# Causal mask as six rows of the stacked queries and keys and four 32x32 triangles, in place of one 128x128 mask matmul per head

## The chip, the cores and the metric

One Trainium2 chip, one core of it. The metric is the device time of one execution in microseconds (us); "before" is the median of three runs. Engines are named as in the profile: PE is TensorE (PEld its weight loads), DVE VectorE, ACT ScalarE, POOL GpSimd, SP SyncE, which here issues nearly all transfers.

## The reference, cut to what matters

A small transformer with 16 sequences of 256 tokens of width 128: causal attention with 16 heads of width 8, a mixture of eight experts, a second attention without a mask, and the same experts again, each with a layer norm ahead and a residual. Only the first attention has the mask:

```python
scores = jnp.einsum('bhqd,bhkd->bhqk', q, k) * scale
mask = jnp.triu(jnp.full((t, t), NEG, jnp.float32), k=1)
attn = jax.nn.softmax(scores + mask, axis=-1)
out = jnp.einsum('bhqk,bhkd->bhqd', attn, v)
```

## The kernel before

**Stages.** The first attention (layer object `LA`, `causal=True`), expert stage 0, the second attention (`LB`), expert stage 1. The program is unrolled, and each engine has its own list of instructions in an order written out by hand; engines meet through semaphores alone (`after(eng, sem, value)` waits).

**The attention pipeline.** `pipeline` (line 825) runs steps j = 0 to 19; in step j five batches are in work at once: projection of batch j, stacking of j-1, scores and row maxima of j-2 (`S_`), transposed scores, exponentials and weighted values of j-3 (`T_`), output of j-4 (`O_`). Each engine's part of a step is one function (`pe_step`, `act_step`, `dve_step`, `pool_step`, `sp_step`), a loop over the 16 heads with the other work hung on given heads.

**Stacked queries and keys.** Queries and keys are split into three bfloat16 terms. SP writes the terms to memory in HBM (`sp_terms`, lines 787 to 793) and reads them back (`sp_stack`, line 803) so that the six products of terms lie on 48 partitions (`ROWS`), for eight heads each in partitions 0 to 47 and 64 to 111 of `qst` and `kst`. Three copies of both rotate over the batches (`RING`). Two more rows, 48 and 49, hold the negated row maximum for the transposed scores: the maximum, as two terms, in `qst` (`max_rows`, lines 814 and 817), and -1 in `kst`, set once by POOL (line 1730).

**Scores and maxima, per head h in `pe_step`.** PE writes the scores of 128 queries into `psS[h % 2]`: queries 0 to 127 against keys 0 to 127 (128 columns), queries 128 to 255 against all keys (256 columns), line 346, from one half of the partitions (`r64`). Between these it writes the transposed scores of the batch one step further on into `psT[1 - par]`, line 354, with the two rows of the maximum, from the other half (`m64`). Then one matmul over the whole array adds the mask to the two diagonal 128x128 blocks of `psS`: line 373, identity as weights, `trib` (0 on and below the diagonal, -3e38 above) as 256 columns. Its end raises `S`; DVE then takes the row maxima (line 658) and raises `mx`. Scores of head h wait for the maximum of head h-2, as `psS` has two buffers. The transposed scores get no mask: after the exponential (ACT, line 540) POOL sets what lies above the diagonal to zero (line 774).

**What follows the mask on PE,** by head: 1 transposes of the maxima (line 333, eight columns at partition 0), then weighted values (312); 2 transposes of the input (263); 4 and 11 transposes of the output (319); 5, 9 and 13 weighted values (312: four heads at once, 32 columns each, on four quarters of the output partitions); 6 and, after the values, 13 another transpose (324); 8 and 14 the output projection (328); 12 the values' projection (413); at 0, 3, 7, 10 and 15 the scores of the next head (346). The query and key projection (270) comes after the values of head 5.

**DVE beside the maxima:** `low_max` (620) after heads 2 and 10, `normalise` (628, 630) after 5 and 12, the subtractions of the split (614) after 11 and 14, `vp` (690) after 13, `residual` (638) after 9 and 15, `mxu` (646) ahead of heads 0 and 8.

**SP's order.** At the start: part of x, weights and biases, the rest of x, the constants (`cst`, line 1708); then its steps; then `sp_ffn(0)`, which as soon as the routing has told the experts issues their weights for two tiles (lines 1397 and 1400), waits for the scattered tokens and loads them (1407). The first expert matmul is line 1331.

Of the kernel before, what the change touches and what calls it, by code (L numbers as in the profile page):

```python
# [3 lines left out]

# [3 lines left out]
F32 = mybir.dt.float32  # L8
# [6 lines left out]
P = 128  # L15
B, T, D = 16, 256, 128
H, HD = 16, 8
NBLK = B * T // P
TERMS = 6
ROWS = TERMS * HD  # L20
E, HID = 8, 512
HB = HID // P
G = 2
# [6 lines left out]
EARLY = 2 * SIZE[0] - E + 1  # L30
MIXED = OWN - EARLY
CST_DESC, CST_TILE, CST_HEAD, CST_TRIU = 0, E, E + TILES, E + TILES + P
CST_COLS = CST_TRIU + P
FETCH = 3
EPS = 1e-5
NEG = -3.0e38
MINUS_ONES = struct.unpack("<f", bytes([0x80, 0xBF, 0x80, 0xBF]))[0]
DEPTH_SCALE = float(12.0 ** -0.5)
PCH = 23

# [1 line left out]
RING = 3  # L42
# [24 lines left out]
def build(nc, A, out):  # L67
    with ExitStack() as ctx:
# [6 lines left out]
        def sem(name):  # L75
            return ctx.enter_context(nc.semaphore(name))
# [43 lines left out]
        st = sb("st", [P, 4])  # L120
# [61 lines left out]
        s_xlast = sem("s_xlast")  # L182
        s_lnA = sem("s_lnA")
        s_const = sem("s_const")
        s_const_dve = sem("s_const_dve")
        s_chain = sem("s_chain")
        s_ln = [sem("s_ln0"), sem("s_ln1"), sem("s_ln2"), sem("s_ln3")]
# [34 lines left out]
        def layer(tag, causal):  # L222
            L = Layer()
            L.tag, L.causal = tag, causal
            L.s = {n: sem(f"{tag}_{n}") for n in SEMS}
            L.w_in = sb(f"w_in{tag}", [P, 4, D])
            L.w_perm = sb(f"w_perm{tag}", [P, 2, D])
            L.b_in, L.b_perm = b_in, b_perm
            L.b_wide = sb(f"b_wide{tag}", [P, 2, D])
            L.b_col = sb(f"b_col{tag}", [P, 2])  # L230

            L.pe_hook = L.act_hook = L.dve_hook = L.pool_hook = L.sp_hook = None
            return L

# [55 lines left out]
        def pe_step(pe, L, j, c, P_, V_, S_, T_, O_):  # L290
# [44 lines left out]

            for h in range(H):
                par, t = h % 2, h // 2
                r64 = slice(64 * par, 64 * par + ROWS)
                m64 = slice(64 * (1 - par), 64 * (1 - par) + ROWS + 2)
                def scores(half):  # L340

                    ps, q_, k_ = psS[par], qst[rS], kst[rS]
# [14 lines left out]
                if S_:  # L357
                    if h == 0:
                        after(pe, s["stack"], 64 * (bS + 1))
                    after(pe, s["mx"], 16 * bS + h - 1)  # L360
                    last_s = scores(0)
                if T_:
# [7 lines left out]
                    last_t = scores_t(1)  # L370
                    last_t.then_inc(s["ST"], 1)
                if S_ and L.causal:
                    last_s = nc.tensor.matmul(psS[par][:, 0:3 * P].rearrange("p (a k) -> p a k", a=3)[:, 0:3:2, :],  # L373
                                              identb[:], trib[:].unsqueeze(1).to_broadcast([P, 2, P]),
                                              start=False, stop=True, skip_group_check=True)
                if S_:
                    last_s.then_inc(s["S"], 1)
                if T_ and h in (5, 9, 13):
# [428 lines left out]
        def sp_step(sp, L, j, c, P_, V_, S_, T_, O_):  # L807
            s = L.s
            bS, bT = j - 2, j - 3

            def max_rows(b, u, r):
                after(sp, s["m2"], 2 * b + u + 1)
                after(sp, s["mrow"], 32 * (2 * b + u))
                sp.dma_start(scr_m[u], mrow[:]).then_inc(s["mscr"], 16)
                after(sp, s["mscr"], 16 * (2 * b + u + 1))
                for par in range(2):
                    sp.dma_start(qst[r][64 * par + ROWS:64 * par + ROWS + 2, 4 * u:4 * u + 4, :],
                                 scr_m[u, 4 * par:4 * par + 4].rearrange("t k q -> k t q")).then_inc(s["mrow"], 16)

            def beside(point):  # L820
                if L.sp_hook:
                    L.sp_hook(sp, j, point)

            stack = 0 <= j - 1 < B
            if stack:
                for o in range(2):
                    sp_terms(sp, L, j - 1, o)
            beside(0)
            if T_:
                max_rows(bT, 1, (c - 3) % 3)  # L830
            if stack:
                for o in range(2):
                    sp_stack(sp, L, j - 1, o)
            beside(1)
            if S_:
                max_rows(bS, 0, (c - 2) % 3)
            beside(2)
            beside(3)
# [584 lines left out]
        def load_layer(sp, L, weights, biases):  # L1423
            for i, (w, b) in enumerate(zip(weights, biases)):
# [3 lines left out]
                sp.dma_start(L.b_in[0:1, i, :] if i < 2 else L.b_wide[:, i - 2, :],  # L1428
                             row_ if i < 2 else row_.to_broadcast([P, D])).then_inc(done, 16)

        def sp_ffn(sp, l):
            def dispatched(g):

# [269 lines left out]
        def _(sp):  # L1703
# [2 lines left out]
            sp.dma_start(x[:, 4:HALF, :], x_dram[:, 4:HALF, :]).then_inc(s_xrest, 16)  # L1706
            sp.dma_start(x[:, HALF:, :], x_dram[:, HALF:, :]).then_inc(s_xlast, 16)
            sp.dma_start(cst[:], A["const"]).then_inc(s_cst, 16)
            pipeline(sp_step, sp, LA)
            sp_ffn(sp, 0)  # L1710
            pipeline(sp_step, sp, LB, 2)
            sp_ffn(sp, 1)
# [6 lines left out]
        def _(pool):  # L1719
# [4 lines left out]
                                    pattern=[[-1, P]], channel_multiplier=1).then_inc(s_const, 1)  # L1724
            nc.gpsimd.affine_select(out=trib[:], in_=trib[:], compare_op=ALU.is_ge, fill=NEG, base=0,
                                    pattern=[[-1, P]], channel_multiplier=1).then_inc(s_const, 1)
            for r in range(RING):
                if r == 0:
                    nc.gpsimd.memset(zero[:], 0.0).then_inc(s_zero, 1)
                ins = nc.gpsimd.memset(kst[r][:].rearrange("p t q -> p (t q)").bitcast(F32), MINUS_ONES)  # L1730
            pipeline(pool_step, pool, LA)
            pool_ffn(pool, 0)
            pool.wait_ge(s_half, 2)
# [53 lines left out]
def constants():  # L1787
# [5 lines left out]
    p = np.arange(P)  # L1793
    c[:, CST_HEAD:CST_HEAD + P] = p[:, None] // HD == p[None, :] // HD
    c[:, CST_TRIU:CST_TRIU + P] = p[:, None] < p[None, :]
    return c


# [26 lines left out]
```

## Time and profile before

| what | value |
|---|---|
| median of 3 runs | 1270.0 us (1263.23 to 1278.34) |
| the profiled execution | 1276.22 us, span 1274.3 us |
| mean granted clock of PE | 0.871 |
| PE busy | 1072.8 us (84%) |
| DVE / ACT / POOL busy | 758.8 / 582.7 / 540.8 us |

Rows of groups give: line, engine, operation, out<-in, shapes, count | busy us, mean ns | idle before. Rows of the order of time give: start, length, engine, line, operation, and in brackets the idle time before it with what ended it. An instruction's length holds its passage through the array, so on PE the distance between starts tells more than the lengths. `x4` means four merged instructions.

### The profile page before, as it was taken

The numbers are of one execution on the slowest core, as the hardware profiler recorded it, in microseconds if no ns is written. First come the engines' busy times: TensorE is split into PE (matmuls) and PEld (weight loads), VectorE is DVE, ScalarE is ACT, GpSimd is POOL, SyncE is SP. The second block draws the span as 40 slices with busy tenths as digits, with TensorE's granted clock in tenths as the row PEclk, the third lists the DMA queues.
The fourth block names the chain that finished last, engine by engine and source line by source line (L and its number), as shares of the span: only waits on it lengthen the run. The fifth ranks groups of instructions, "written<-read, shape, count | busy, mean of one in ns | idle before, by whom it ended". The sixth has DMA issues, their size and how long they took to land.

```text
span 1274.3 us, 29010 instructions
## 1 busy us (share of the span) xinstructions
PE 1072.8 (84%) x9198; PEld 732.6 (57%) x9198; DVE 758.8 (60%) x2336; ACT 582.7 (46%) x1257; POOL 540.8 (42%) x1010
## 2 busy tenths in 40 slices
PE   3989999878799899987788889998867898999930
PEld 1444555443388799986333344443522787999930
DVE  5687778866564233556666878888574542334422
ACT  2466777534422233233456668887545322223210
POOL 2234444326804401544866636455536045014335
PEclk9998999876679999998577879998756799999975
DMA  6355444722238688876332323333202386888742
GB/s 157 84 134 143 103 103 119 192 68 52 72 106 244 204 242 244 255 210 174 75 97 67 81 77 78 95 84 77 51 21 78 90 235 210 247 242 245 239 133 67
DMA packets 201721, 175.04 MB, mean 137 GB/s; under 512 B 19812, under 2 KB 160616, under 8 KB 201576
## 3 DMA queue, kind: packets, MB, share of 16 engines
q1 hardware_dynamic: 193384, 156.41, 44.8%
q0 software_dynamic: 8192, 16.79, 4.4%
q8 instruction: 79, 1.29, 0.4%
q14 instruction: 66, 0.54, 0.1%
HBM read 122.99 MB, written 50.14 MB: 136 GB/s over the span
## 4 chain that ended last, share of the span: by engine, by line
PE 51%; DVE 13%; issue 8%; POOL 5%; another core or an unknown queue 2%; DMA 2%; ACT 1%; SPq 0%; ACTq 0%; DVEq 0%; POOLq 0%
PE psS L1331 9%; PE psT L1338 8%; PE psO L312 6%; PE psO L1354 5%; PE psS L346 5%; PE psN L1354 4%; POOL xg L1222 3%; DVE mx L658 3%; PE psT L354 2%; PE psM L270 2%; PE psN L319 2%; PE psO L953 1%; PE psM L1319 1%; PE psN L328 1%
## 5 line engine op out<-in xcount | busy, mean ns | idle before, releaser
L658 DVE TENSOR_REDUCE mx<-psS 128x3 f32<-128x384 f32 (+1 forms) x512 | 312.1, 618 | 140.4 <-PE psS L346 61.4
L346 PE MATMUL psS<-kst,qst 48*128 48x256 bf16 (+1 forms) x1024 | 207.3, 292 | 59.2 <-DVE mx L658 43.2
L545 ACT ACTIVATE pT<-psT,scb 128x512 f32<-128x512 f32 x256 | 194.4, 778 | 75.3 <-PE psT L354 54.6
L1387 DVE TENSOR_TENSOR hT<-sg,psT 128x512 f32<-128x512 f32 x142 | 97.4, 686 | 203.4 <-PE psT L1338 83.1
L354 PE MATMUL psT<-qst,kst 50*128 50x256 bf16 (+1 forms) x1024 | 200.9, 289 | 6.9 <-ACT pT L545 4.6
L1222 POOL DMA_INDIRECT xg<-xn,slot x128 | 123.8, 967 | 169.3 <-DVE ysb L1382 76.0
L1372 ACT ACTIVATE sg<-psS 128x512 f32<-128x512 f32 x142 | 84.8, 597 | 199.9 <-PE psS L1331 168.3
L774 POOL TENSOR_SCALAR_AFFINE_SELECT pT<-pT 128x256 f32<-128x256 f32 x256 | 104.3, 415 | 135.0 <-ACT pT L540 133.0
L346 PEld LDWEIGHTS psS<-kst,qst 48*128 48x128 bf16 x1024 | 68.0, 98 | 159.8 <-DVE mx L658 78.7
L312 PE MATMUL psO<-pT,vp 128*32 128x256 f32 (+1 forms) x2048 | 151.9, 424 | 5.8 <-POOL pT L774 5.8
L1331 PE MATMUL psS<-xTt,wgc 128*128 128x128 f32 x1136 | 154.0, 279 | 0.9 <-issue 0.8
L1338 PE MATMUL psT<-xTt,wuc 128*128 128x128 f32 x1136 | 152.9, 278 | 1.9 <-DMA wuc<-in_L_ffn_Wu 1.4
L540 ACT ACTIVATE pT<-psT 128x384 f32<-128x384 f32 x256 | 122.4, 490 | 56.4 <-PE psT L354 51.1
L1331 PEld LDWEIGHTS psS<-xTt,wgc 128*128 128x128 f32 x1136 | 141.9, 196 | 1.6 <-issue 1.4
L1338 PEld LDWEIGHTS psT<-xTt,wuc 128*128 128x128 f32 x1136 | 140.8, 195 | 2.7 <-DMA wuc<-in_L_ffn_Wu 1.8
L1235 POOL DMA_INDIRECT pT<-eo,slot x64 | 60.6, 947 | 182.0 <-DVE ysb L1382 109.9
L312 PEld LDWEIGHTS psO<-pT,vp 128*32 128x32 f32 x2048 | 60.0, 123 | 67.9 <-issue 37.0
L1364 ACT ACTIVATE xTt<-psM 128x128 f32<-128x128 f32 x142 | 39.2, 276 | 107.7 <-PE psM L1319 54.6
L1354 PE MATMUL psN<-wd,hT 128*128 x576 | 79.4, 281 | 6.5 <-issue 3.5
L1235 POOL DMA_INDIRECT xn<-eo,slot x64 | 60.9, 952 | 51.3 <-DMA eo<-ysb 33.8
L1354 PE MATMUL psO<-wd,hT 128*128 x560 | 76.7, 280 | 3.6 <-issue 3.2
L373 PE MATMUL psS<-trib,identb 128*128 128x256 bf16 x256 | 78.1, 305 | 0.0
(215 smaller groups left out, 1556.4 us busy)
## 6 DMA issues: line engine op xcount, KB each, us to landing
wgc<-in_L_ffn_Wg SPq DMA_DIRECT2D x142, 256.0 KB
wuc<-in_L_ffn_Wu SPq DMA_DIRECT2D x142, 256.0 KB
scr_part<-part SPq DMA_DIRECT2D x128, 128.0 KB, 2.1
qst<-scr_part SPq DMA_DIRECT2D x64, 192.0 KB
kst<-scr_part SPq DMA_DIRECT2D x64, 192.0 KB
xin<-xg SPq DMA_DIRECT2D x142, 64.0 KB
eo<-ysb SPq DMA_DIRECT2D x142, 64.0 KB
scr_part<-part SPq DMA_DIRECT2D x32, 192.0 KB, 1.9
```

The source lines that it names most:

```text
L312: last = nc.tensor.matmul(psO[q // 2][32 * i:32 * i + 32, o0 + dst[0]:o0 + dst[1]], vp[r][:, kb, h, :], pT[:, h % 8, src[0]:src[1]], start ...
L346: return nc.tensor.matmul(ps[:, c0:c0 + n], q_[r64, t, q0], k_[r64, t, 0:n], start=(half == 0), stop=True, skip_group_check=True)
L354: return nc.tensor.matmul(ps[:, c0:c0 + T - q0], k_[m64, t, half * P:half * P + P], q_[m64, t, q0:T], start=True, stop=True, skip_group_ch ...
L540: nc.scalar.activation(pT[:, g % 8, 0:cols], psT[g % 2][:, 0:cols], ACT.Exp, scale=float(HD) ** -0.5).then_inc(s["exp"], 1)
L545: nc.scalar.activation(pT[:, g % 8, 0:cols], psT[g % 2][:, 0:cols], ACT.Exp, scale=scb[r][:, 0, i:i + 1], bias=scb[r][:, 1, i:i + 1]).then ...
L658: nc.vector.tensor_reduce(mx3[:, u, 0:n, pos:pos + 1].rearrange("p a b -> p (a b)"), psS[h % 2][:, 0:kcols(L)].rearrange("p (a k) -> p a k ...
L774: nc.gpsimd.affine_select(out=d, in_=d, compare_op=ALU.is_ge, fill=0.0, base=0, pattern=[[0, 2], [1, P]], channel_multiplier=-1).then_inc( ...
L1222: nc.gpsimd.indirect_dma_start(xg, bass.IndirectOffsetOnAxis(ap=slot[g][:, i, k:k + 1], axis=0), xn[:, BASE[g] + k, :], None).then_inc(r_s ...
L1235: nc.gpsimd.indirect_dma_start(gathered(g, pair), None, eo[0:(OWN, TILES)[g] * P, :], bass.IndirectOffsetOnAxis(ap=slot[g][:, i, k:k + 1], ...
L1331: last = nc.tensor.matmul(psS[p][:, cols], wgc[n % FETCH][:, cols], xTt[n % FETCH][:], start=True, stop=True, skip_group_check=True)
L1338: last = nc.tensor.matmul(psT[p][:, cols], wuc[n % FETCH][:, cols], xTt[n % FETCH][:], start=True, stop=True, skip_group_check=True)
L1354: last = nc.tensor.matmul(psY[p][:, 0:P], hT[(n0 + k - 2) % FETCH][:, hb, :], wd[:, bass.ds(e + hb * P, P)], start=(hb == 0), stop=(hb == ...
```

## The change

Two things together make the mask. For blocks of 32 columns, six rows are added to the stack: row (a, i) of the queries is 1 for the queries of the 32-block i of half a and 0 elsewhere, and row (a, i) of the keys is -3e38 for the keys of half a in 32-blocks above i, and 0 elsewhere. Their product puts -3e38 on the blocks above the diagonal blocks of each half, in the scores and in the transposed scores as well (where POOL still sets them to zero later). The diagonal 32x32 blocks themselves get a triangle by four matmuls of 32x32 weights and 64 columns, each on its own quarter of rows and of output partitions. The stack then has 54 rows in the first attention and the maximum rows are 54 and 55; the second attention keeps 48.

The rows come by transfers from a wider constant array: 12 at the start (six rows of the queries, eight of the keys, for three copies and two halves), after the constants. When the last transposed scores of the first attention are done, SP writes -1 into rows 48 and 49 of the keys by six more transfers, ahead of `sp_ffn(0)`. PE waits for them (`s_rows`) ahead of head 0 of each step. POOL's fill of the keys with -1 goes.

```diff
+SUB = 32
+COARSE = 2 * (P // SUB - 1)
...
+            L.rows = ROWS + COARSE if causal else ROWS
...
-                r64 = slice(64 * par, 64 * par + ROWS)
-                m64 = slice(64 * (1 - par), 64 * (1 - par) + ROWS + 2)
+                r64 = slice(64 * par, 64 * par + L.rows)
+                m64 = slice(64 * (1 - par), 64 * (1 - par) + L.rows + 2)
...
                     if h == 0:
                         after(pe, s["stack"], 64 * (bS + 1))
+                        after(pe, s_rows, 16 * 4 * RING if L.causal else 16 * 6 * RING)
...
                 if S_ and L.causal:
-                    last_s = nc.tensor.matmul(psS[par][:, 0:3 * P].rearrange("p (a k) -> p a k", a=3)[:, 0:3:2, :],
-                                              identb[:], trib[:].unsqueeze(1).to_broadcast([P, 2, P]),
-                                              start=False, stop=True, skip_group_check=True)
+                    for i in range(P // SUB):
+                        sub = slice(SUB * i, SUB * i + SUB)
+                        diag = psS[par][sub, 0:3 * P].rearrange("p (a k) -> p a k", a=3)[:, 0:3:2, sub]
+                        last_s = nc.tensor.matmul(diag, identb[sub, sub],
+                                                  trib[sub, sub].unsqueeze(1).to_broadcast([SUB, 2, SUB]),
+                                                  start=False, stop=True, skip_group_check=True)
...
-                    sp.dma_start(qst[r][64 * par + ROWS:64 * par + ROWS + 2, 4 * u:4 * u + 4, :],
+                    sp.dma_start(qst[r][64 * par + L.rows:64 * par + L.rows + 2, 4 * u:4 * u + 4, :],
...
+        def load_rows(sp, st, row0, c0, lo, hi):
+            for r in range(RING):
+                for par in range(2):
+                    p0 = 64 * par + row0
+                    sp.dma_start(st[r][p0:p0 + hi - lo, :, :].bitcast(F32),
+                                 A["const"][lo:hi, c0:c0 + P].unsqueeze(1).to_broadcast([hi - lo, 8, P])
+                                 ).then_inc(s_rows, 16)
...
             sp.dma_start(cst[:], A["const"]).then_inc(s_cst, 16)
+            load_rows(sp, qst, ROWS, CST_MASK, 0, COARSE)
+            load_rows(sp, kst, ROWS, CST_MASK + P, 0, COARSE + 2)
             pipeline(sp_step, sp, LA)
+            sp.wait_ge(LA.s["ST"], 16 * B)
+            load_rows(sp, kst, ROWS, CST_MASK + P, COARSE, COARSE + 2)
             sp_ffn(sp, 0)
...
-            for r in range(RING):
-                if r == 0:
-                    nc.gpsimd.memset(zero[:], 0.0).then_inc(s_zero, 1)
-                ins = nc.gpsimd.memset(kst[r][:].rearrange("p t q -> p (t q)").bitcast(F32), MINUS_ONES)
+            nc.gpsimd.memset(zero[:], 0.0).then_inc(s_zero, 1)
```

## Rows read from the trace of the kernel before

**Rows 1.** The page: busy time of the engines; the mask matmul's group.

```profile
PE 1072.8 (84%) x9198; PEld 732.6 (57%) x9198; DVE 758.8 (60%) x2336; ACT 582.7 (46%) x1257; POOL 540.8 (42%) x1010
...
L373 PE MATMUL psS<-trib,identb 128*128 128x256 bf16 x256 | 78.1, 305 | 0.0
```

**Rows 2.** Windows, 103 to 220 us: length, busy times, clock, DMA share, GB/s.

```profile
103.00:220.00 117.00, 113.17 (x1257) 59.83 (x1257) 93.70 (x247) 82.14 (x199) 51.36 (x124) 1.00 0.45 108
```

**Rows 3.** Order of time on PE: masks of head 0, two steps.

```profile
147.31 0.28 PE L373 MATMUL psS<-trib,identb 128*128 128x256 bf16 x1
148.05 0.23 PE L346 MATMUL psS<-kst,qst 48*128 48x128 bf16 x1 [0.46 <-DVE mx L658]
...
163.18 0.28 PE L373 MATMUL psS<-trib,identb 128*128 128x256 bf16 x1
```

**Rows 4.** Waits, 103 to 220 us: total us, times, longest.

```profile
DVE mx L658 <- PE psS L373: 20.4, 30, 1.3
PEld psS L373 <- issue: 18.6, 118, 0.2
```

**Rows 5.** Order of time on DVE: maxima of heads 6, 10, 15.

```profile
154.63 1.15 DVE L658 TENSOR_REDUCE mx<-psS 128x3 f32<-128x384 f32 x2 [1.29 <-PE psS L373]
...
158.22 0.56 DVE L658 TENSOR_REDUCE mx<-psS 128x3 f32<-128x384 f32 x1 [0.84 <-PE psS L373]
...
163.32 0.55 DVE L658 TENSOR_REDUCE mx<-psS 128x3 f32<-128x384 f32 x1
```

**Rows 6.** Order of time on PE: three masks and what follows each.

```profile
140.44 0.28 PE L373 MATMUL psS<-trib,identb 128*128 128x256 bf16 x1
140.65 0.86 PE L312 MATMUL psO<-pT,vp 128*32 128x256 f32 x16
...
142.03 0.28 PE L373 MATMUL psS<-trib,identb 128*128 128x256 bf16 x1
142.24 0.23 PE L346 MATMUL psS<-kst,qst 48*128 48x128 bf16 x1
142.25 0.28 PE L354 MATMUL psT<-qst,kst 50*128 50x256 bf16 x1
142.31 0.27 PE L346 MATMUL psS<-kst,qst 48*128 48x256 bf16 x1
142.37 0.22 PE L354 MATMUL psT<-qst,kst 50*128 50x128 bf16 x1
142.51 0.28 PE L373 MATMUL psS<-trib,identb 128*128 128x256 bf16 x1
142.63 0.27 PE L319 MATMUL psN<-ident,oT 128*128 128x128 f32 x1
```

**Rows 7.** The same, cut so that one, then four value matmuls have started.

```profile
140.65 0.40 PE L312 MATMUL psO<-pT,vp 128*32 128x256 f32 x1
...
140.65 0.42 PE L312 MATMUL psO<-pT,vp 128*32 128x256 f32 x4
```

**Rows 8.** Order of time on PE, first batch: a mask and the next scores.

```profile
31.36 0.40 PE L373 MATMUL psS<-trib,identb 128*128 128x256 bf16 x1
31.68 0.50 PE L346 MATMUL psS<-kst,qst 48*128 48x128 bf16 x2
```

**Rows 9.** Order of time at the start: SP's transfers, the first scores.

```profile
6.32 5.82 SPq L1708 DMA_DIRECT2D cst<-in_const  x1
...
17.08 0.33 SPq L787 DMA_DIRECT2D scr_part<-part  x1
...
28.25 0.48 PE L346 MATMUL psS<-kst,qst 48*128 48x128 bf16 x2 [7.39 <-DMA kst<-scr_part]
```

**Rows 10.** Order of time at the hand-over to the experts.

```profile
331.74 0.40 SPq L1400 DMA_DIRECT2D wuc<-in_L_ffn_Wu  x1
...
345.42 0.50 PE L354 MATMUL psT<-qst,kst 50*128 50x256 bf16 x2
...
363.73 1.94 PE L1331 MATMUL psS<-xTt,wgc 128*128 128x128 f32 x8
```

More of the change, by code:

```diff
@@ L1 @@
 import math
-import struct
 from contextlib import ExitStack
@@ L32 @@
 CST_DESC, CST_TILE, CST_HEAD, CST_TRIU = 0, E, E + TILES, E + TILES + P
-CST_COLS = CST_TRIU + P
+CST_MASK = CST_TRIU + P
+CST_COLS = CST_MASK + T
 FETCH = 3
@@ L36 @@
 NEG = -3.0e38
-MINUS_ONES = struct.unpack("<f", bytes([0x80, 0xBF, 0x80, 0xBF]))[0]
 DEPTH_SCALE = float(12.0 ** -0.5)
@@ L184, in build @@
         s_const = sem("s_const")
+        s_rows = sem("s_rows")
         s_const_dve = sem("s_const_dve")
@@ L1795, in constants @@
     c[:, CST_TRIU:CST_TRIU + P] = p[:, None] < p[None, :]
+    t = np.arange(T)
+    rows = np.zeros((2, COARSE + 2, T), np.float32)
+    for i in range(COARSE):
+        a, sub = i // (COARSE // 2), i % (COARSE // 2)
+        rows[0, i] = t // SUB == a * (P // SUB) + sub
+        rows[1, i] = np.where((t // P == a) & (t % P // SUB > sub), NEG, 0.0)
+    rows[1, COARSE:] = -1.0
+    bits = (rows.view(np.uint32) >> 16).astype(np.uint16).view(np.float32)
+    c[0:COARSE + 2, CST_MASK:CST_MASK + T] = bits.transpose(1, 0, 2).reshape(COARSE + 2, T)
     return c
```

## The prediction

> **What bounds the kernel now.** I read the busy table first, then the clock by stretches, the waits of the stretch in which the change acts, and last the order of time of single heads. TensorE (PE) is the busiest engine, and the mask matmul alone is 78.1 us of records for 256 heads, with a mean of 305 ns [rows 1]. These records overlap others and are no price. The mask belongs to the first attention layer, whose heads run from 28 to 345 us [rows 9, 10]. In its steady part, 103 to 220 us, PE is busy 113.17 of 117 us at a granted clock of 1.00, that is 2.4 GHz, and VectorE (DVE) 93.70 [rows 2]. One step of 16 heads, counted from the first mask of a step to the first of the next, takes 163.18 - 147.31 = 15.87 us [rows 3]; seven of the sixteen steps with a mask look like that, to within 0.4 us.
>
> Neither engine bounds a whole step. In this stretch DVE's row maximum waited 30 times for a mask, 20.4 us in all [rows 4], about four times a step. From the mask of head 10 on, DVE paces: its maximum starts at 158.22 after a wait for the mask, and DVE then stays almost unbroken until the maximum of head 15 at 163.32 [rows 5]. Ahead of the second head PE itself waits 0.46 us for DVE [rows 3]. From there to head 10, PE paces, except at heads 2 and 6, where the way through DVE is about as long or longer (the maximum of head 6 at 154.63, after a gap of 1.29 us [rows 5], releases the scores of head 8).
>
> So two things count: how long the mask holds PE, and how soon after the scores the mask is done.
>
> **What one mask costs before.** A mask at 142.03 is followed by 64-row score matmuls at 142.24: 0.21 us. One at 140.44 is followed by the 32-column matmuls of the values at 140.65: 0.21 again. One at 142.51 is followed by full-array transposes at 142.63: only 0.12 [rows 6]. Two matmuls on one half of the rows show the stream: 128 columns take 142.31 - 142.24 = 0.07, 256 columns 142.37 - 142.25 = 0.12, so 128 columns are 0.05 and 256 are 0.10. The mask's 256 columns thus leave 0.11 us for emptying the array where the next tile has another shape, and 0.02 where it has the same. Ahead of the mask the last score matmul (142.37) to the mask (142.51) is 0.14: 0.05 of stream and 0.09 of emptying; the weight load of the mask waited for "issue" at every one of 118 heads, 18.6 us in all [rows 4, 6].
>
> **What one mask costs after.** The coarse rows ride in the score matmuls: they make 54 rows out of 48 and still 56 of 64 in the transposed ones. Columns and instructions stay. A 48-row form of 256 columns is 0.27 long beside 0.28 of a 50-row one [rows 6], so I price six more rows at nothing, with 0.01 a matmul as the bound, and that overlapped. The full-array mask goes, and four pairs of weight load and matmul of 64 columns come, on four separate 32x32 tiles. Each streams 0.025. No such form is in the trace. From below, the matmuls of the values use four separate column quarters of one bank: one alone spans 0.40, four of them 0.42, so they start 0.007 apart [rows 7]. From above, if each tile had to empty before the next, the spacing would be 0.025 + 0.11 = 0.135. I take 0.007, since that row is nearest: small tiles, separate quarters, one bank. The mask then takes 3 x 0.007 + 0.025 = 0.045 of stream and, as its shape now differs from all others, always 0.11 to empty: 0.16. The emptying ahead of it stays.
>
> Three kinds of head follow. Where the next is a score or value matmul, 0.21 becomes 0.16: -0.055. Where the next is a full-array matmul, 0.12 becomes 0.16: +0.04. Where DVE waits, the mask is done 0.10 - 0.045 = 0.055 earlier. By the code and the trace the steady step has on its path:
> - heads 1, 4 and 8, followed by full-array work: +0.04, +0.025 (0.13 before), +0.04
> - head 2 (+0.04) and head 3 (-0.055, and 0.02 of wait for head 2's maximum) together: -0.04
> - heads 5 and 9, followed by value matmuls: -0.055 each
> - heads 6, 10 and 14, where DVE waits: -0.055 each.
> Heads 0, 7, 11, 12, 13 and 15 lie beside a DVE path. The sum is 0.105 - 0.04 - 0.275 = -0.21 us a step, and -1.5 over seven steps. That is little, because seven of the 16 heads had no change of shape behind the mask, and now get one.
>
> The masks at the lower clock gain more. There the mask is 0.40 long and the next scores come 31.68 - 31.36 = 0.32 after it [rows 8]. The mean of 305 ns against 0.28 and 0.40 means about 49 such masks [rows 1, 6, 8], 22 of them in the first two batches, the others where routing sets the pace. Their stream halves in speed: 0.21 becomes 0.05 + 0.02, so 0.32 becomes about 0.19, -0.13 each. I put half of them on the path: -3.2 us.
>
> By the Trainium skill (TensorE: Matmul & The Clock Gate, Part 1, "Wait — 56ns, not 53.3ns?") matmul starts are never closer than about 25 ns however small they are. With that spacing the mask would hold PE 0.21, the steady step would lose 0.33 us, and the sum would come to about 1 us slower than before, as an estimate from that page. By that rule, the values' matmuls could not stand 0.007 apart on separate quarters as they do [rows 7], so I don't take it.
>
> **The start.** SP issues 12 more transfers ahead of its first step. It is free from 6.32 + 5.82 = 12.14, and the first store of split queries was issued at 17.08 [rows 9]. At 0.33 us (that issue's length) to half as much again, 12 take 4 to 6 us and end at 16.1 to 18.1. Their 336 KB also queue behind x and the larger constants, ahead of that store. What is late behind it is the stack, and so the first scores, which waited for it until 28.25 [rows 9]. I take +1 us; 0 if all hides, +6 if none does. POOL's three fills of the keys go; POOL then idles before its next work, so nothing is gained.
>
> **The hand-over.** SP now waits for the last transposed scores (345.42), and issues six small transfers (2 to 3 us) ahead of the expert weights, which before were all issued by 331.74 + 0.40. What is queued behind this wait is four weight loads of 256 KB and the first token loads. The weights now leave by about 351, and the first expert matmul starts at 363.73 [rows 10]. The 13 us between hide them: 0. If that cover failed, I would allow 3 us. In the second layer nothing but one satisfied wait is added.
>
> Sum: -1.5 - 3.2 + 1 = -3.7 us. The profiled execution took 1276.2 us (span 1274.3), which is 0.5% over the median of the three runs, 1270.0. So 1272.5 in its terms, -0.3%, and 1266 against the median. A measurement of this kernel can tell about 1% from no change; the forecast lies inside that.
>
> **The rivals.**
> 1. The four triangles run one after another, as they write one PSUM bank from four row groups. For it: in every row the two row halves that run together write different banks (psS and psT) [rows 6]. Against it: four column quarters share a bank without it [rows 7]. The price from the spacing on one row half, 0.07 for 128 columns, is 0.045 for 64. The mask then holds PE 0.27, full-array heads pay +0.15, score, value and DVE heads +0.06. Added up as above (head 6 then goes over PE, +0.085) a steady step loses 0.95 us: seven are 6.7, the masks at the lower clock (0.37 for 0.32, half of them) 1.2, the 95 heads of the other steps at full clock, half of them at 0.06, 3, the start 1. That is +12 us, 1282. At the upper bound of 0.135 a step loses 3.9 us, 16 steps 62, and 1332. It decides from a spacing of about 0.015, where a steady step gains nothing. The Trainium skill (TensorEngine Tiling (Array Packing), Gotcha 1: PSUM Pressure) states it as a rule: different row tiles can't access one bank at the same time. Its time is the one just given; no row before has such tiles.
> 2. Small tiles need no emptying. Then 0.09 ahead of the mask goes too, and behind it 0.02 stands for 0.11: a path head gains 0.13 to 0.22, a step 1.45, seven steps 10, the masks at the lower clock 6, the other heads 3, less 1 for the start: -18 us, 1252. Against it: each of the 118 heads waits there, and both other changes of shape pay 0.21 [rows 4, 6].
> 3. The steady stretch loses its full clock, as PE streams less (0.055 us a head). For it: the first batch runs at the lower clock beside waits [rows 8]. Against it: 103 to 220 us held 1.00 [rows 2]. At the lower clock a mask with its emptying alone goes from 0.16 to 0.19, other streams double; three such steps at 5 us more each (an estimate: a third of their PE time) would give +11 in all, 1281.
>
> **How the numbers follow.** Forecast 0.62, rival 1 0.17, rival 2 0.13, rival 3 or a bad start 0.08. The likeliest case alone reaches from 1260 to 1273 (more or fewer late masks on the path, a start of 0 to +6). The range, 1250 to 1287, takes in rival 2 and the cheap form of rival 1, and leaves out its upper bound. Faster by over 1% is rival 2 and 0.05 for late masks that all lie on the path: 0.18. Slower by over 1% is rival 1, whose cheap form is about at that bound and whose dear one far over it, less a third of it, and most of rival 3 or a bad start: 0.18. Within 1%: 0.64.
>
> **What would show it.** Four triangle matmuls starting 0.01 apart or less, the next matmul 0.16 after the first whatever it is, transposes included; the first mask 0.14 to 0.15 behind the last score matmul; steady steps of 15.6 to 15.8 us; DVE's wait for the mask some 2 us smaller; first scores near 29; first expert matmul still not waiting for weights. A spacing over 0.015, a lower clock after 103 us or first scores after 31 would make it wrong.

## The result and the profile after

| | median | runs | profiled execution |
|---|---|---|---|
| before | 1269.89 us (1262.38 to 1281.40) | 14 | 1276.22 us, clock 0.871 |
| after | 1281.22 us (1275.04 to 1293.41) | 14 | 1286.96 us, clock 0.860 |

The ratio is 1.010, with a 95% interval from 1.0067 to 1.0134: the change makes the kernel 1% slower. 1266 was forecast, with 0.18 on slower by more than 1%.

I read the profile after by the steps of the prediction: the mask, the step, the start and the hand-over, then the clock.

**The mask.** The order of time on PE, one step at full clock: the four triangles (line 380), what is right ahead of them, and what follows.

```profile
157.20 0.22 PE L357 MATMUL psT<-qst,kst 56*128 56x128 bf16 x1
157.35 0.21 PE L380 MATMUL psS<-trib,identb 32*32 32x64 bf16 x4
157.49 0.23 PE L349 MATMUL psS<-kst,qst 54*128 54x128 bf16 x1
...
157.76 0.21 PE L380 MATMUL psS<-trib,identb 32*32 32x64 bf16 x4
157.90 0.66 PE L322 MATMUL psN<-ident,oT 128*128 128x128 f32 x4
...
158.75 0.21 PE L380 MATMUL psS<-trib,identb 32*32 32x64 bf16 x4
158.89 0.86 PE L315 MATMUL psO<-pT,vp 128*32 128x256 f32 x16
...
162.24 0.21 PE L380 MATMUL psS<-trib,identb 32*32 32x64 bf16 x4
162.37 0.49 PE L331 MATMUL psN<-w_inA,onT 128*128 128x128 f32 x2
```

The view of line 380's instructions has their durations: the shortest, the median, the longest in ns.

```profile
L380 PE MATMUL psS<-trib,identb x1024: 197/198/232, 28.7 to 339.9; 32*32 32x64 bf16 x171
```

One triangle is 0.198 long and four together 0.21, so the four start some 0.01 us apart from first to last, 0.003 each. The next matmul starts 0.13 to 0.14 after the first triangle whatever it is: scores, values, transposes or projection. Against [rows 6] that is 0.07 less ahead of scores and values, 0.02 more ahead of full-array work. The emptying ahead of the mask stayed: 157.35 - 157.20 = 0.15 with the stream of the last scores in it, for 0.14 before. Rival 1 (triangles one after another) is out by this row alone, and so is rival 2 (no emptying).

By the Trainium skill (TensorE: Matmul & The Clock Gate, Part 3, The mechanism), matmuls on tiles of different row groups start about 4 ns apart; the 0.003 here agrees. The two rules weighed in the prediction, the 25 ns between starts and the row tiles that can't share a PSUM bank, don't hold for these four tiles, which share one bank in separate quarters of partitions.

**A second matmul behind the mask.** The order of time on PE and on its weight loads (PEld), after: projection behind triangles.

```profile
162.23 0.10 PEld L380 LDWEIGHTS psS<-trib,identb 32*32 32x32 bf16 x4 [0.15 <-issue]
162.37 0.30 PEld L331 LDWEIGHTS psN<-w_inA,onT 128*128 128x128 f32 x2
```

The same in the kernel before.

```profile
155.60 0.10 PEld L373 LDWEIGHTS psS<-trib,identb 128*128 128x128 bf16 x1 [0.15 <-issue]
155.60 0.31 PEld L328 LDWEIGHTS psN<-w_inA,onT 128*128 128x128 f32 x2
...
155.72 0.39 PE L328 MATMUL psN<-w_inA,onT 128*128 128x128 f32 x2
```

Before, the projection's first weight load starts together with the mask's and lies under its 256 columns; after, it starts only where the projection itself does, 0.14 behind the triangles. One projection is 0.28 long in both, so the second of the pair starts 0.39 - 0.28 = 0.11 after the first before, and 0.49 - 0.28 = 0.21 after it now. From mask to second projection 0.23 became 0.35: +0.12, where I priced +0.04. The Trainium skill (TensorEngine Tiling (Array Packing), Tiling Modes, Key Properties) says that a change of the tiling mode drains TensorE; these rows agree: the mask lies 0.15 behind the last scores, and the next matmul 0.13 to 0.14 behind the mask. That the second of the pair is late is another matter: run 5 shows the same 0.21 without any change of shape.

**The step, the start, the hand-over.** Windows of after: two neighbouring steps (135.06 to 169.48), and the whole first attention in three parts. Columns as in [rows 2].

```profile
28.28:119.22 90.94, 85.20 (x959) 42.18 (x959) 65.93 (x189) 47.61 (x111) 29.32 (x68) 0.87 0.47 115
119.22:219.72 100.50, 96.99 (x1325) 52.85 (x1321) 76.12 (x193) 68.14 (x163) 42.52 (x103) 0.93 0.42 100
219.72:361.00 141.28, 115.85 (x1253) 59.46 (x1250) 100.94 (x344) 65.42 (x151) 68.09 (x127) 0.71 0.34 93
135.06:153.64 18.58, 18.02 (x225) 9.45 (x221) 12.80 (x33) 11.58 (x28) 7.13 (x18) 0.82 0.37 89
153.64:169.48 15.84, 15.24 (x225) 8.50 (x221) 12.61 (x33) 11.24 (x28) 7.07 (x18) 1.00 0.47 104
```

The same three parts before, cut at the same scores.

```profile
28.25:115.26 87.01, 81.62 (x718) 38.43 (x719) 65.64 (x189) 47.46 (x111) 29.56 (x68) 0.94 0.51 120
115.26:210.52 95.26, 92.42 (x1033) 48.87 (x1032) 75.44 (x193) 67.41 (x163) 42.55 (x102) 1.00 0.45 105
210.52:345.60 135.08, 110.26 (x1010) 54.74 (x1010) 99.86 (x344) 65.35 (x151) 67.94 (x126) 0.77 0.39 105
```

At full clock a steady step takes 15.84 for the 15.87 of [rows 3]: a gain of 0.03 where 0.21 was forecast. But three of after's steps ran at 0.81 or 0.82 and took 18.4 to 18.6. DVE, ACT and POOL are as busy in such a step as in its neighbour; only PE's work is longer. A step at 0.82 has 18.58 x (1 - 0.82) x 2 = 6.7 us at the lower level, 1.2 GHz, and loses 18.58 - 15.84 = 2.74: about 0.4 us for each us at the lower level. All three parts lost time, 3.9, 5.2 and 6.2 us, and in all three the clock is lower than before. The layer ends 15.4 us later (361.0 for 345.6); the rest of this execution was 4.7 us shorter.

DVE's waits for the mask grew from 103 to 220 us, where 2 us less were forecast: 28.3 us for the 20.4 of [rows 4]. The growth lies in the steps at the lower clock: a step at full clock has 2.9 us of them (153.64 to 169.48), as before (147.31 to 163.18), and one at 0.82 has 5.4 (135.06 to 153.64).

```profile
DVE mx L665 <- PE psS L380: 28.3, 39, 2.2
PEld psS L380 <- issue: 19.0, 110, 0.3
```

The order of time at the start, for [rows 9]: 12 transfers at 0.34 each, and neither the store behind them nor the first scores are late.

```profile
12.40 2.07 SPq L1442 DMA_DIRECT2D qst<-in_const  x6
14.51 2.05 SPq L1442 DMA_DIRECT2D kst<-in_const  x6
16.95 0.35 SPq L794 DMA_DIRECT2D scr_part<-part  x1
...
28.28 0.47 PE L349 MATMUL psS<-kst,qst 54*128 54x128 bf16 x2 [7.55 <-issue]
```

And at the hand-over, for [rows 10].

```profile
360.84 0.50 PE L357 MATMUL psT<-qst,kst 56*128 56x256 bf16 x2
...
379.15 0.43 PE L1338 MATMUL psS<-xTt,wgc 128*128 128x128 f32 x1
```

From the last transposed scores to the first expert matmul it is 18.31 in both (363.73 - 345.42 before): the six transfers cost nothing.

### The profile page after: what moved, and what is told of

Its sections match the earlier page's. It is cut to its first block, busy times and chain, and to the rows that moved or that the text cites. A ratio compares the mean times of both kernels' runs of the same rounds, so it can differ in the third digit from the quotient of the medians.

```text
span 1285.0 us, 30561 instructions
## 1 busy us (share of the span) xinstructions
PE 1081.6 (84%) x9966; PEld 743.6 (58%) x9966; DVE 761.9 (59%) x2336; ACT 583.9 (45%) x1257; POOL 537.8 (42%) x1007
## 4 chain that ended last, share of the span: by engine, by line
PE 64%; DVE 14%; issue 9%; POOL 6%; DMA 2%; ACT 2%; another core or an unknown queue 1%; SPq 1%; DVEq 0%; ACTq 0%; POOLq 0%
PE psO L315 9%; PE psS L1338 9%; PE psT L1345 8%; PE psS L349 7%; PE psO L1361 5%; PE psN L1361 4%; DVE mx L665 4%; PE psM L273 3%; POOL xg L1229 3%; PE psT L357 3%; PE psN L322 3%; PE psS L380 2%; PE psO L960 2%; PE psN L331 1%
## 5 line engine op out<-in xcount | busy, mean ns | idle before, releaser
L349 PE MATMUL psS<-kst,qst 48*128 48x256 bf16 (+2 forms) x1024 | 210.0, 295 | 61.5 <-DVE mx L665 44.5
L357 PE MATMUL psT<-qst,kst 50*128 50x256 bf16 (+2 forms) x1024 | 202.7, 292 | 8.0 <-ACT pT L552 6.2
L315 PE MATMUL psO<-pT,vp 128*32 128x256 f32 (+1 forms) x2048 | 157.5, 437 | 6.0 <-POOL pT L781 6.0
L349 PEld LDWEIGHTS psS<-kst,qst 54*128 54x128 bf16 (+1 forms) x1024 | 68.5, 98 | 155.6 <-DVE mx L665 78.2
L1361 PEld LDWEIGHTS psN<-wd,hT 128*128 128x128 f32 x576 | 69.8, 191 | 13.5 <-issue 13.1
```

Of the source, the lines that this page charges most:

```text
L315: last = nc.tensor.matmul(psO[q // 2][32 * i:32 * i + 32, o0 + dst[0]:o0 + dst[1]], vp[r][:, kb, h, :], pT[:, h % 8, src[0]:src[1]], start ...
L349: return nc.tensor.matmul(ps[:, c0:c0 + n], q_[r64, t, q0], k_[r64, t, 0:n], start=(half == 0), stop=True, skip_group_check=True)
L357: return nc.tensor.matmul(ps[:, c0:c0 + T - q0], k_[m64, t, half * P:half * P + P], q_[m64, t, q0:T], start=True, stop=True, skip_group_ch ...
L1361: last = nc.tensor.matmul(psY[p][:, 0:P], hT[(n0 + k - 2) % FETCH][:, hb, :], wd[:, bass.ds(e + hb * P, P)], start=(hb == 0), stop=(hb == ...
```

## The experiments

Three theories stood at first. The clock theory: PE streams fewer columns and is granted the lower clock for longer. The triangle (later: shape) theory: the change of tile shape costs PE's time directly. The rows theory: the six rows, their transfers and waits cost it. The mean clock below is the mean of the granted clocks recorded for a kernel's runs, and "steady" is one of the six like steps in the middle of the layer, at full clock.

| kernel | ratio to before (95%) | mean clock | steady step, us |
|---|---|---|---|
| before | 1 | 0.878 | 15.88 |
| the change | 1.010 (1.0067 to 1.0134) | 0.863 | 15.84 |
| 1 full mask, rows kept | 0.9986 (0.9952 to 1.0019) | 0.880 | 15.88 |
| 2 triangles, no rows | 1.0177 (1.0097 to 1.0258) | 0.849 | 15.84 |
| 3 no triangles | 0.9899 (0.9829 to 0.9970) | 0.870 | 14.78 |
| 4 filler at head 0 | 1.0100 (1.0064 to 1.0136) | 0.866 | 15.84 |
| 5 full-array mask, 64 columns | 0.9998 (0.9957 to 1.0039) | 0.866 | 15.42 |
| 6 mixed masks | 1.0015 (0.9980 to 1.0049) | 0.875 | 15.60 |
| 7 filler at seven heads | 1.0118 (1.0052 to 1.0184) | 0.866 | 16.35 |
| 8 before, filler in two steps | 1.0020 (0.9987 to 1.0052) | 0.880 | 15.88 |
| 9 triangles and a full matmul | 1.0185 (1.0130 to 1.0239) | 0.882 | 17.48 |
| 10 mixed masks, both fillers | 0.9978 (0.9947 to 1.0010) | 0.883 | 15.60 |

**1. The rows kept, the full mask back** (from after; the fill is a tenth, as coarse rows and mask add up here).

```diff
-                    for i in range(P // SUB):
...
+                    last_s = nc.tensor.matmul(psS[par][:, 0:3 * P].rearrange("p (a k) -> p a k", a=3)[:, 0:3:2, :],
+                                              identb[:], trib[:].unsqueeze(1).to_broadcast([P, 2, P]),
...
-            nc.gpsimd.affine_select(out=trib[:], in_=trib[:], compare_op=ALU.is_ge, fill=NEG, base=0,
+            nc.gpsimd.affine_select(out=trib[:], in_=trib[:], compare_op=ALU.is_ge, fill=0.1 * NEG, base=0,
```

> Changed kernel with its coarse rows, transfers and waits, but one 128x128 mask matmul per head again in place of the four triangles (its values a tenth, so that the sums stay finite). Clock theory (fewer streamed columns on PE let the granted clock fall in the steady steps): as before, ratio 1.00 within 0.4%, granted clock 1.00 from 103 to 220 us, steady steps 15.8 to 15.9 us. Rows theory (the 54-row forms, the transfers or the wait for them cost): slower by about 1%, as the change. Triangle theory (four small tiles and their changes of shape cost): ratio 1.00.

1268.06 us, as before, with the clock as before. Rows, transfers and waits cost nothing that can be measured.

**2. Triangles without rows** (from before; only the full mask is replaced, so the maxima take in the blocks above the diagonal ones).

```diff
+                    for i in range(4):
+                        sub = slice(32 * i, 32 * i + 32)
+                        diag = psS[par][sub, 0:3 * P].rearrange("p (a k) -> p a k", a=3)[:, 0:3:2, sub]
...
```

> Kernel before with the four triangles in place of the mask matmul, and nothing else: no coarse rows, no transfers, POOL's fill stays; the maxima leave out the mask on the blocks above the diagonal ones. Clock theory: as the change, 1.005 to 1.015 of before, with lower-clock stretches in steady steps. Rows theory: 1.00 or a little less. Triangle theory: 1.01.

1293.61 us, clock 0.849, steady step 15.84. The triangles alone bring the loss. One part of the clock theory's expectation missed: no steady step ran at the lower clock (116.17 to 211.21 us held 1.00), and the lower clock lay ahead of and behind that stretch (0.88 and 0.64). That the loss is larger than the change's own isn't explained; the two intervals overlap.

**3. The change without its triangles** (the four matmuls left out, so the maxima take in the upper parts of the diagonal 32x32 blocks).

```diff
-                if S_ and L.causal:
-                    for i in range(P // SUB):
...
```

> Changed kernel without the triangles: the maxima leave out the mask inside the diagonal 32x32 blocks; nothing stands in their place. Clock theory: less work, yet no gain: 1.005 to 1.02 of before, at least three steady steps at the lower clock. Triangle theory: about 0.14 us of PE and the emptying ahead of it (0.09) go from 256 heads, of which about half are on the path: faster than before by 1% or more. Rows theory: slower than before by up to 1%, at full clock in the steady steps.

1261.29 us. The steady step is 14.78. The window of the six of them, at a clock of 1.00:

```profile
112.30:201.04 88.74, 80.61 (x940) 42.78 (x937) 73.94 (x193) 66.58 (x162) 49.25 (x103) 1.00 0.48 113
```

The clock theory's expectation missed, and the triangle theory's, faster by 1% or more, came. The fewest columns of all did not lower the clock in this stretch; the mean clock still fell, 0.870 for 0.878. Triangles and the emptying around them thus hold 15.84 - 14.78 = 1.06 us of a step, so there was time to win; and a rule "fewer columns, lower clock" is too simple, as the steps are shorter here too.

**4. Filler behind head 0** (from after: eight full-array matmuls of 128 columns a step into a bank that is free, their results unread).

```diff
+                if S_ and L.causal and h == 0:
+                    after(pe, s["oT"], 2 * bO + 1)
+                    for _ in range(8):
+                        nc.tensor.matmul(psO[0][:, 0:P], identb[:], identb[:],
+                                         start=True, stop=True, skip_group_check=True)
```

> Changed kernel with eight extra full-array matmuls of 128 columns behind the triangles of head 0 of each step, into a bank that is free there; PE waits for DVE at that place (about 0.6 us in the trace of the change), and nobody reads them. Clock theory: the lower-clock stretches in the steady steps (at 62, 137 and 171 us) go or get fewer, time 0.995 to 1.003 of before. Rows and triangle theories: added work, so 1.01 of before or more.

1281.80 us: no gain. In its profile no steady step ran at the lower clock, but the profiled execution is the fastest of its ten (1273.40 us, 0.875); the mean over the runs rose only to 0.866, and the last steps lost what they lose in the change. The expectation missed: columns added in one place did not make up for those taken at every head.

**5. The full-array mask, cut to 64 columns** (from before; most of the mask is left out, and no tile is small).

```diff
-                    last_s = nc.tensor.matmul(psS[par][:, 0:3 * P].rearrange("p (a k) -> p a k", a=3)[:, 0:3:2, :],
-                                              identb[:], trib[:].unsqueeze(1).to_broadcast([P, 2, P]),
+                    last_s = nc.tensor.matmul(psS[par][:, 0:3 * P].rearrange("p (a k) -> p a k", a=3)[:, 0:3:2, 0:32],
+                                              identb[:], trib[:, 0:32].unsqueeze(1).to_broadcast([P, 2, 32]),
```

> Kernel before with its one full-array mask matmul cut from 256 to 64 columns (the first 32 keys of each diagonal block); the maxima leave out the mask on the other keys. No rows, no small tiles. Clock theory (the loss of the change is time at the lower clock, which comes when PE streams fewer columns): the columns go as in the change, so more lower-clock time in the first layer than before, and 1.00 to 1.01. Shape theory (the loss comes from the 32x32 tiles: each full-array matmul behind them has its weight load in the open, 165 for 109 ns and 213 for 112 between starts): no change of shape, the mask 0.08 us shorter, 0.993 or less.

1275.52 us, ratio 0.9998. Windows of two neighbouring steps, of the layer's last part, and of the whole layer:

```profile
113.33:131.39 18.06, 17.30 (x173) 8.84 (x173) 12.78 (x33) 11.34 (x28) 7.23 (x17) 0.81 0.45 104
131.39:146.81 15.42, 14.66 (x173) 8.01 (x172) 12.60 (x33) 11.03 (x28) 7.16 (x17) 1.00 0.38 106
...
208.54:350.40 141.86, 115.36 (x1010) 57.54 (x1010) 101.30 (x344) 65.64 (x151) 68.02 (x126) 0.68 0.37 100
27.70:350.40 322.70, 284.40 (x2759) 145.29 (x2760) 243.02 (x724) 179.09 (x423) 140.42 (x296) 0.83 0.43 107
```

A step is 0.46 shorter at full clock, which over sixteen steps would be 7 us. It is given back: steps at 0.81 stand beside steps at 1.00, and the last part takes 141.86 at 0.68, for 135.08 at 0.77 before. This is the run that separates the theories: no small tiles and the same instructions, only 64 columns for 256, and nearly the lower clock of the change (0.866 and 0.863).

It also shows why the second projection is late. The order of time on PE and on its weight loads, 64-column mask and projection:

```profile
139.68 0.20 PE L373 MATMUL psS<-trib,identb 128*128 128x64 bf16 x1
139.74 0.38 PE L328 MATMUL psN<-w_inA,onT 128*128 128x128 f32 x1
...
139.67 0.10 PEld L373 LDWEIGHTS psS<-trib,identb 128*128 128x128 bf16 x1 [0.15 <-issue]
139.74 0.30 PEld L328 LDWEIGHTS psN<-w_inA,onT 128*128 128x128 f32 x2
```

The projection follows after 0.06, with no change of shape between; its pair is 0.49 long, as in after, so the second comes 0.21 after the first here too, and here too the first weight load starts only with the projection. The 0.21 in place of 0.11 thus goes with the short mask, not with the small tiles. From mask to second projection it is 0.27: 0.04 over before's 0.23. The other 0.08 of after's 0.35 come with the change of shape.

**6. Mixed masks** (from after: the full mask at seven heads followed by full-array work, triangles at the other nine, head 14 among them; fill as in 1).

```diff
+                if S_ and L.causal and h not in (1, 2, 4, 6, 8, 11, 12):
...
+                if S_ and L.causal and h in (1, 2, 4, 6, 8, 11, 12):
+                    last_s = nc.tensor.matmul(psS[par][:, 0:3 * P].rearrange("p (a k) -> p a k", a=3)[:, 0:3:2, :],
...
```

> Changed kernel, but heads 1, 2, 4, 6, 8, 11 and 12, behind which a full-array matmul follows, have one 128x128 mask matmul again (values a tenth), the other nine keep the triangles. Shape theory: the open weight loads go, the shorter mask stays where it pays: steady steps 15.3 to 15.7 us, 0.990 to 0.997 of before. Clock theory: nine heads still stream less, lower-clock time between before and the change, 0.998 to 1.007.

1274.51 us, step 15.60, clock 0.875: between before and the change in both. The step gains 0.28 over before, so the triangles at those seven heads cost the change 15.84 - 15.60 = 0.24 a step.

**7. Filler at the seven heads** (from after: two full-array matmuls of 128 columns behind the triangles, up to step 13).

```diff
+                if S_ and L.causal and j < 14 and h in (1, 2, 4, 6, 8, 11, 12):
+                    after(pe, s["oT"], 2 * bO + (1 if h < 5 else 2))
+                    for _ in range(2):
+                        nc.tensor.matmul(psO[0 if h < 5 else 1][:, 0:P], identb[:], identb[:],
...
```

> Changed kernel with two extra full-array matmuls of 128 columns behind the triangles of the same seven heads (steps up to 13), into a bank that is free there; nobody reads them. Clock theory: most of the lost columns are back, lower-clock time up to step 13 as before, 1.000 to 1.006. Shape theory: the weight loads hide behind the filler, but the filler itself holds PE by as much, 1.01 or more.

1288.89 us. The steady step is 0.51 longer, and the clock of the runs is 0.866 still. It came out where the shape theory put it. In its profile, the fastest of its four (1282.42 us), the six steady steps held 1.00 (118.61 to 216.69 us); the steps behind step 13 have no filler.

**8. The kernel before with filler in two steps** (56 matmuls of 128 columns at head 12 of steps 5 and 13).

```diff
+                if L.causal and j in (5, 13) and h == 12:
+                    for _ in range(56):
+                        nc.tensor.matmul(psO[1][:, 0:P], identb[:], identb[:],
...
```

> Kernel before with 56 extra full-array matmuls of 128 columns (3 us) at head 12 of steps 5 and 13, where PE waits 3 to 4 us for DVE's norm; they write a bank that is free there and nobody reads them. Clock theory: the lower-clock stretches that begin at 93 and 229 us before go or start later, steps 5, 6, 13 and 14 get shorter by 3 to 6 us in sum, 0.995 to 0.998. Shape theory, or the clock having nothing to do with what PE streams: no gain, 1.00 or a little more.

1276.11 us: no gain, so the expectation missed. In its profile steps 5, 6, 13 and 14 have no lower clock, but that execution is the fastest of its ten (1263.19 us, 0.888 for a mean of 0.880).

**9. Triangles, and a full-array matmul of 256 columns behind them at every head** (from after; its weights are zero, so it adds nothing).

```diff
...
+                    last_s = nc.tensor.matmul(psS[par][:, 0:3 * P].rearrange("p (a k) -> p a k", a=3)[:, 0:3:2, :],
+                                              zero[:].bitcast(BF16)[:, 0:P],
+                                              identb[:].unsqueeze(1).to_broadcast([P, 2, P]),
...
```

> Changed kernel with one more full-array matmul of 256 columns behind the four triangles of each head (zeros as weights, so it adds nothing), ahead of the signal to DVE: the columns of the old mask are back, the triangles stay. Clock theory: the mean granted clock goes back from about 0.863 to 0.875 or more, and the first layer has no more lower-clock time than before (about 55 us up to its last scores), though every head now does more; each head pays 0.1 to 0.25 us, about half on the path, so 1.01 to 1.02. If the columns don't matter for the clock: clock 0.863 or less, and 1.02 or more.

1299.54 us at a clock of 0.882. With all shape changes of the change kept and before's columns added, the clock is back, in the three parts of the layer too:

```profile
28.02:125.88 97.86, 94.42 (x1039) 46.88 (x1039) 66.57 (x189) 48.33 (x111) 29.24 (x68) 0.93 0.45 108
125.88:230.75 104.87, 103.82 (x1417) 57.85 (x1416) 76.25 (x193) 69.31 (x163) 42.74 (x102) 1.00 0.39 95
230.75:371.60 140.85, 118.43 (x1330) 61.48 (x1330) 100.09 (x343) 65.23 (x151) 67.22 (x125) 0.79 0.35 93
```

Added up as (1 - clock) x 2 x length, the layer has 73 us at the lower level, before has 73, and the change 120. The last part takes 140.85 with a matmul more at each head, for 141.28 in the change: there the higher clock pays for the added work. The kernel as a whole is the slower for it, as its steady step is 1.64 longer. The four triangles are thus not what lowers the clock; giving back the 256 columns at every head restores it.

**10. Mixed masks with the fillers of 4 and 8** (from 6).

```diff
+                if S_ and L.causal and h == 0:
...
+                if L.causal and j in (5, 13) and h == 12:
...
```

> The mixed kernel (triangles only where a score or value matmul follows) with both fillers: eight full-array matmuls of 128 columns behind head 0 of each step, and 56 at head 12 of steps 5 and 13, all in PE's waits for DVE. Clock theory: steady steps 15.6 us at full clock (15.88 before), no lower clock in steps 5, 6, 13 and 14: 4 to 6 us faster than before, 0.994 to 0.998. If fillers don't hold the clock: 1.000 or more.

1272.41 us, 0.9978 (0.9947 to 1.0010): the clock is 0.883 and the step 15.60, but this can't be told from before. No version tried that masks in full beats both kernels.

**11 and 12. Change and before once more,** for a second profile of each.

> The changed kernel, a second profile. Clock theory: steady steps of 15.84 us wherever the clock is full, 18 to 19 where it is lower, not in the same steps as in the first profile; the last transposed scores of the layer later than in the second profile of before, by about as much as the extra lower-clock time explains (0.3 to 0.4 us for each us of it).

> The kernel before, a second profile, for comparison: steady steps of 15.87 us, at most one of them at the lower clock.

1280.67 and 1274.65 us. Windows of the second profile of the change: the layer's middle and last parts, and step 13.

```profile
112.64:207.67 95.03, 91.54 (x1325) 51.08 (x1321) 75.74 (x193) 67.47 (x163) 42.25 (x103) 1.00 0.45 106
207.67:351.30 143.63, 119.53 (x1254) 60.76 (x1250) 101.14 (x344) 65.82 (x151) 67.96 (x127) 0.68 0.35 91
207.67:231.43 23.76, 20.94 (x224) 10.30 (x221) 19.84 (x78) 11.87 (x28) 7.21 (x18) 0.68 0.61 166
```

And of the second profile of before, the last part and step 13.

```profile
209.25:345.60 136.35, 110.11 (x1011) 54.38 (x1010) 100.39 (x344) 65.31 (x151) 67.72 (x126) 0.77 0.38 104
209.25:230.79 21.54, 17.49 (x174) 8.59 (x174) 19.40 (x78) 11.66 (x28) 7.09 (x17) 0.89 0.67 183
```

Here all six steps from 7 to 12 held 1.00, and the loss (143.63 for 136.35) lies from step 13 on, where routing interrupts PE. Where the lower clock falls moves from one execution to the next; that there is more of it does not. The price expected missed: added up as in 9, the last part has 92 us at the lower level in the change and 63 in before, and is 7.28 longer, about 0.25 us for each us, where 0.3 to 0.4 was expected.

## Why the prediction was wrong

| step of the prediction | forecast | measured |
|---|---|---|
| spacing of the triangles | 0.007 us | 0.003 |
| first triangle to next matmul | 0.16 | 0.14 |
| lower-clock mask to next scores | 0.19 | 0.18 |
| mask followed by a full-array pair | +0.04 | +0.12 (projection) |
| steady step at full clock | -0.21 | -0.03 |
| start, hand-over | +1, 0 | 0, 0 |
| clock from 103 to 220 us | 1.00, as before | 0.91 and 0.98 (two profiles) |
| lower-clock masks | -3.2 us | -0.8 in the first step; the rest outweighed by more lower clock |

The row on the clock answers to [rows 2] by this window of after. The time from a lower-clock mask to the next scores, 31.41 - 31.23, answers to [rows 8] by the order of time in the first batch.

```profile
103.00:220.00 117.00, 113.49 (x1522) 61.66 (x1514) 86.38 (x217) 78.29 (x186) 48.52 (x118) 0.91 0.42 98
```

```profile
31.23 0.24 PE L380 MATMUL psS<-trib,identb 32*32 32x64 bf16 x4
31.41 0.50 PE L349 MATMUL psS<-kst,qst 54*128 54x128 bf16 x2
```

The first step took 15.7 us in both profiles of before and 14.9 in both of the change, near what half of its 16 masks at 0.13 would give. The prediction took that batch for one at the lower clock by the length of its masks, 0.40; the granted clock reads 1.00 there (28.25 to 43.94 before), so what slows those masks isn't shown by it.

**The step that failed is the clock.** The sum took the granted clock as it was, and only rival 3 moved it. I held against that rival that 103 to 220 us had kept 1.00 [rows 2]. That is the clock of a kernel whose mask streams 256 columns a head; it doesn't tell how far that kernel was from losing it. A lower clock after 103 us was among the signs that would make the prediction wrong, and it came. Rival 3's mechanism is the one that came, but it had 0.08 together with a bad start. That its price, 1281, met the median is luck: it put three steady steps at 5 us each, where in one profile two of the six lost 2.7 each and in the other none did. Its place was half right: the steady stretch lost its clock in one profile and kept it in the other, while the steps around the routing, which it didn't name, lost in both. Rival 1's 1282 lies as near and is out by its spacing. What the runs show: with 256 columns at every head the mean clock is 0.878 to 0.882 (before, 1, 9), with triangles or without; with 64 columns it is 0.849 to 0.866 (the change, 2, 5, and also 4 and 7 with filler in some places), and with the full mask at seven heads 0.875 (6). From 0.878 to 0.863 is, by (1 - clock) x 2 x span, some 310 and 352 us at the lower level: 42 us more. At the 0.4 of the steady steps that is, as an estimate, up to 17 us, against 11.3 measured.

At a like clock the change isn't slower: its three runs at 0.867 to 0.869 took 1275.04 to 1276.78 us, and the three of before at 0.867 to 0.869, recorded beside runs 5 to 10, took 1276.61 to 1282.95.

**The term that was mis-sized** is the head followed by full-array work. I counted the first matmul behind the mask and not the second, whose weight load had lain under the mask's 256 columns. Split as in run 6, my -0.21 was +0.09 for its seven heads and -0.30 for the other nine. Measured, the seven cost 0.24 a step, and the nine gain 0.28, about as forecast. With it right, the sum would have been -0.03 x 7 = -0.2 us in place of -1.5: the forecast would still have been "no change". Without the clock the steps would not have been slower.

**Open:** what in PE's work decides the granted clock, as run 3 has the fewest columns and not the lowest clock; why filler at head 0 or at seven heads raises the mean clock so little; why the kernel without triangles keeps its clock in the steady stretch; why triangles without rows are slower than with them.

## What to carry to other kernels

A matmul that looks like waste may hold something up: here taking 192 columns from each head lowered the mean clock, from 0.878 to 0.866 even without small tiles, and the second matmul behind the mask came later. Before pricing a cut in streamed columns on a kernel that PE paces, ask which stretches already run partly at the lower clock, price each us of it from a step seen at both levels (here about 0.4), and give "more lower clock" a real chance, even where the stretch shows 1.00. Price a shorter matmul, or one of another shape, by the distance to the second matmul behind it, not the first.

## What was not expected of the hardware

- The granted clock of a step with the same work was 1.00 or 0.82 from one step to the next, with PE busy 96% and 97% of it; the step at 0.82 was 2.74 us longer.
- Four 32x32 tiles that write one PSUM bank started 0.003 us apart, closer than the 0.007 of the value matmuls on four column quarters [rows 7].
- How soon the second of two projections followed the first went with the length of the matmul ahead of both: 0.11 behind a full-array mask of 256 columns, and 0.21 behind one of 64 columns and behind four 32x32 triangles alike.
